# Projection stage of a graph and mixture-of-experts layer: a row-sum operand moved from SBUF to PSUM, the other PSUM banks single

## The chip, the cores and the metric

The kernel runs on one core of a Trainium2 chip. The metric is the device time of one execution in microseconds. The core has TensorE (PE in the rows, its weight loads PEld), VectorE (DVE), ScalarE (ACT), GpSimd (POOL) and the queue of SyncE (SP), from which the DMAs named here are issued. SBUF is the on-chip memory that all of them use; PSUM holds what TensorE writes, here in 8 banks of 512 float32 columns on 128 partitions.

## The reference

The input is x (2048 x 256, float32) and adj (2048 x 2048, int32). Two layers follow one another, each with a residual. Cut to what the first stage of the kernel computes:

```python
n  = layernorm(x)
s  = adj @ n[:, 0]                           # one weighted sum per row of adj
s  = where(sum(adj, axis=1) > 0, s, 0)       # one plain sum per row of adj
x1 = x + relu(n @ w_self.T + s[:, None] * sum(w_neigh, axis=1)[None, :])
n2 = layernorm(x1)
q, k, v = n2 @ Wq + bq, n2 @ Wk + bk, n2 @ Wv + bv
```

Then come attention of 8 heads over 2048 rows, a layer norm, the choice of one of 8 experts for each row, and that expert's two matrix products with a GELU between them. Nothing after q, k and v is touched by the change.

## The kernel before

Four stages run one after the other, with a barrier between them: projection (`phase_project`, the first 121 us of 874), attention, routing, experts. The change is in the first alone.

The projection works on 16 row tiles of 128 rows (`NT`), and from the second norm on in 8 pairs of tiles (`PAIRS`). Ahead of the loop, the first column of the normalised x is spread over all partitions: VectorE builds four blocks of diagonals (L274), TensorE multiplies each by a matrix of ones (L327) into one PSUM bank each, the two banks `ps_t` and the two banks `ps_g`, and ScalarE copies the four banks into the SBUF tile `xn0` (L404, 128 x 2048). VectorE, TensorE and, by its order, ScalarE begin the loop only when the last of these copies is there (`N_SPREAD`, L279, L329, L445).

In the loop each engine has its own written order, and semaphores join them. For row tile t:

- **SyncE** loads the adj tile of 1 MB into a ring of six (L150 to L154). Tile t + 6 waits until both sums over tile t are done. In the same queue stand the stores of the split keys and queries (L179), which wait for GpSimd's `split`, and those of x1 and n2 (L184, L187).
- **GpSimd** makes the normalised tile (`normalise`, L197) two tiles ahead. For each pair it makes the second norm (`second_norm`, L203 and twice L206) and splits four chunks of keys and queries into high and low half-precision parts (`split`, L213 and L215).
- **TensorE** transposes the normalised tile (`turn`, L337), multiplies it with w_self (`own`, L346), transposes the pair's second norm (`second`, L356), and makes the values (`values`, L366) and four chunks of keys and queries (`queries_keys`, L378). One instruction of the program is several matmul records in the trace: `own` or one chunk is 4, `values` is 8.
- **ScalarE** sums each adj tile (`count`, L413) and copies out of PSUM what TensorE made: `keep_xn` (L420), `keep_xn2` (L428), `keep_values` (L433), `keep_qk` (L442).
- **VectorE** makes the weighted sum over the adj tile against `xn0` (`sum_row`, L285, one pass over 2048 columns), and then, for the tile before, `finish` (L289): it needs ScalarE's count (L293) and TensorE's `own` product (L295), adds the residual (L298) and takes the statistics of the second norm (L301 to L306, the last two only for odd tiles).

`made_at(t)` (L137) says which chunks TensorE makes in round t: for even t from 4 on chunk 0 of pair (t - 4)/2, for odd t chunks 1, 2 and 3 of that pair. `second` of pair p stands in round 2p + 3, `values` in round 2p + 4, the splits of pair p in rounds 2p + 5 and 2p + 6.

The eight PSUM banks are: two `ps_t`, two `ps_g`, two `ps_q` (keys and queries), one `ps_y` (transposes of the second norm) and one `ps_v` (values). With two banks TensorE may write one while the other is read: `own(t)` waits for the `finish` of tile t - 2, and a chunk waits for the copy of the chunk two before it.

Of the kernel before, what the change touches and what calls it, by code (L numbers as in the profile page):

```python
# [4 lines left out]
F32 = mybir.dt.float32  # L5
# [7 lines left out]
P = 128  # L13
N = 2048
# [8 lines left out]
GT = 4  # L23
# [51 lines left out]
def phase_project(nc, T, dr):  # L75
# [8 lines left out]
    with ExitStack() as ctx:  # L84
# [9 lines left out]
        ident, v_all = T["ident"], T["v_all"]  # L94
        x_all, xn2_all = sb("x_all", [P, NT, D]), sb("xn2_all", [P, NT, D])
        adj_b = sb("adj_b", [P, RING, N], I32)
        xn0 = sb("xn0", [P, N])
        junk_v, junk_a = sb("junk_v", [P, N]), sb("junk_a", [P, N])
        ones = sb("ones_a", [P, P])
        ws, wn = sb("ws", [P, KC, D]), sb("wn", [P, KC, D])  # L100
# [14 lines left out]
        qk16 = sb("qk16", [P, KEPT, 2, PW], F16)  # L115
        diag = junk_v[:, :].rearrange("p (t q) -> p t q", t=NT)

        ps_t, ps_g, ps_q = ([ps(f"ps_{w}{n}") for n in range(2)] for w in "tgq")
        ps_y, ps_v = ps("ps_y2"), ps("ps_v")

        x_in, w_in, b_in, qkv_in = [sem(f"x_in{g}") for g in range(NG)], {w: sem(f"{w}_in") for w in ("wn", "ws")}, sem("b_in"), sem("qkv_in")
        adj_in = [sem(f"adj_in{r}") for r in range(RING)]
# [9 lines left out]
        rows_stored, qk_stored = sem("rows_stored"), [sem(f"qk_stored{n}") for n in range(KEPT)]  # L132
        block = ctx.enter_context(nc.Block())

        N_SPREAD = NG + 2

        def made_at(t):  # L137

# [104 lines left out]
        def _(dve):  # L243
# [23 lines left out]
            for h in range(2):  # L267
# [4 lines left out]
                for g in range(h * NG // 2, (h + 1) * NG // 2):  # L272
# [3 lines left out]
                                            ALU.mult).then_inc(xn0_diag, 1)  # L276
                nc.vector.scalar_tensor_tensor(nmr[:, part], mean[:, part], -1.0, rstd[:, part], ALU.mult,
                                               ALU.mult).then_inc(x_scaled, 1)
            dve.wait_ge(spread_out, N_SPREAD)  # L279

            def sum_row(t):
                if t:
# [6 lines left out]
            def finish(t):  # L289
                one = slice(t, t + 1)  # L290
                dve.wait_ge(adj_summed, t + 1)
                dve.wait_ge(adj_counted, t + 1)
                link(nc.vector.scalar_tensor_tensor(sg_col[:, one], r_col[:, one], 0.0, s_col[:, one], ALU.is_gt, ALU.mult))  # L293
                dve.wait_ge(self_done, t + 1)
                nc.vector.scalar_tensor_tensor(z_b[:, :], wn_bc[:, :], sg_col[:, one], ps_g[t % 2][:, 0:D],  # L295
                                               ALU.mult, ALU.add).then_inc(z_done, 1)
# [17 lines left out]
        @block.tensor  # L314
        def _(pe):
            pe.wait_ge(consts, 3)
            pe.wait_ge(w_in["ws"], 16)
            for kc in range(KC):
                for dc in range(KC):
                    last = nc.tensor.transpose(ps_y[:, kc * D + dc * P:kc * D + (dc + 1) * P],  # L320
                                               ws[:, dc, kc * P:(kc + 1) * P], ident[:, :])
            last.then_inc(spread, 1)
            pe.wait_ge(wn_diag_s, 1)
            nc.tensor.matmul(ps_v[:, 0:D], ones[:, :], wn_diag[:, :, :], start=True, stop=True).then_inc(spread, 1)
            for g, bank in enumerate((*ps_t, *ps_g)):
                pe.wait_ge(xn0_diag, g + 1)
                nc.tensor.matmul(bank[:, :], ones[:, :], diag[:, g * GT:(g + 1) * GT, :], start=True,  # L327
                                 stop=True).then_inc(spread, 1)
            pe.wait_ge(spread_out, N_SPREAD)  # L329
            pe.wait_ge(qkv_in, 16 * 3)  # L330

            def turn(t):
                pe.wait_ge(xn_ready, t + 1)
                if t >= 2:
                    pe.wait_ge(xnt_ready, t - 1)
                for kc in range(KC):
                    last = nc.tensor.transpose(ps_t[t % 2][:, kc * P:(kc + 1) * P], xn_b[:, t % 2, kc * P:(kc + 1) * P],  # L337
                                               ident[:, :])
                last.then_inc(xn_turned, 1)

            def own(t):
                pe.wait_ge(xnt_ready, t + 1)
                if t >= 2:
                    pe.wait_ge(z_done, t - 1)
                for kc in range(KC):
                    last = nc.tensor.matmul(ps_g[t % 2][:, 0:D], xnt_b[:, t % 2, kc, :], ws_t[:, kc, :],  # L346
                                            start=kc == 0, stop=kc == KC - 1)
                last.then_inc(self_done, 1)

            def second(p):  # L350
                pe.wait_ge(xn2_ready, 2 * p + 2)
                if p:
                    pe.wait_ge(xn2t_kept, p)
                for i in range(2):
                    for kc in range(KC):
                        last = nc.tensor.transpose(ps_y[:, (2 * i + kc) * P:(2 * i + kc + 1) * P],  # L356
                                                   xn2_all[:, 2 * p + i, kc * P:(kc + 1) * P], ident[:, :])
                last.then_inc(xn2_turned, 1)

            def values(p):  # L360
                pe.wait_ge(xn2t_kept, p + 1)
                if p:
                    pe.wait_ge(v_out, p)
                for i in range(2):
                    for kc in range(KC):
                        last = nc.tensor.matmul(ps_v[:, i * D:(i + 1) * D], xn2_t[:, p % 2, kc, i * P:(i + 1) * P], wv[:, kc, :],  # L366
                                                start=kc == 0, stop=kc == KC - 1)
                last.then_inc(v_done, 1)

            def queries_keys(p, c):  # L370
                n = NCH * p + c
                name, part = CHUNKS[c]
                w = wq if name == "qh" else wk
                pe.wait_ge(xn2t_kept, p + 1)
                if n >= 2:
                    pe.wait_ge(qk32_ready, n - 1)
                for kc in range(KC):
                    last = nc.tensor.matmul(ps_q[n % 2][:, 0:PW], w[:, kc, part * P:(part + 1) * P], xn2_t[:, p % 2, kc, :],  # L378
                                            start=kc == 0, stop=kc == KC - 1)
                last.then_inc(qk_done, 1)  # L380

            turn(0)
            for t in range(NT + 4):
                if t + 1 < NT:
                    turn(t + 1)
                if t < NT:
                    own(t)
                for p, c in made_at(t):
                    queries_keys(p, c)
                p, odd = divmod(t - 3, 2)  # L390
                if odd == 0 and 0 <= p < PAIRS:
                    second(p)
                if odd and 0 <= p < PAIRS:
                    values(p)

        @block.scalar
        def _(act):
            act.wait_ge(spread, 1)
            nc.scalar.activation(ws_t[:, :, :].rearrange("p a b -> p (a b)"), ps_y[:, :], ACT.Copy).then_inc(spread_out, 1)
            act.wait_ge(spread, 2)  # L400
            nc.scalar.activation(wn_bc[:, :], ps_v[:, 0:D], ACT.Copy).then_inc(spread_out, 1)
            for g, bank in enumerate((*ps_t, *ps_g)):
                act.wait_ge(spread, g + 3)
                nc.scalar.activation(xn0[:, g * GW:(g + 1) * GW], bank[:, :], ACT.Copy).then_inc(spread_out, 1)  # L404
            act.wait_ge(b_in, 32)
            for w in ("qh", "kh"):
                nc.scalar.activation(b_col[w][:, :], b_in_col[w][:, :], ACT.Copy, scale=QS).then_inc(spread_out, 1)
# [8 lines left out]
            def keep_xn(t):  # L416
                act.wait_ge(xn_turned, t + 1)
                if t >= 2:
                    act.wait_ge(self_done, t - 1)
                nc.scalar.activation(xnt_b[:, t % 2, :, :].rearrange("p a b -> p (a b)"), ps_t[t % 2][:, 0:D],  # L420
                                     ACT.Copy).then_inc(xnt_ready, 1)

            def keep_xn2(p):
# [12 lines left out]
            def keep_qk(p, c):  # L436
                n = NCH * p + c
                name, part = CHUNKS[c]
                act.wait_ge(qk_done, n + 1)
                if n >= KEPT:  # L440
                    act.wait_ge(qk_split, n - KEPT + 1)
                nc.scalar.activation(qk32[:, n % KEPT, :], ps_q[n % 2][:, 0:PW], ACT.Identity, bias=b_col[name][:, part:part + 1],  # L442
                                     scale=QS).then_inc(qk32_ready, 1)

            act.wait_ge(spread_out, N_SPREAD + 2)  # L445
            keep_xn(0)
            for t in range(NT + 4):
                if t < NT:
                    count(t)
                if t + 1 < NT:  # L450
                    keep_xn(t + 1)
                for p, c in made_at(t):
                    keep_qk(p, c)
                p, odd = divmod(t - 3, 2)
                if odd == 0 and 0 <= p < PAIRS:
                    keep_xn2(p)
                if odd and 0 <= p < PAIRS:
                    keep_values(p)

# [935 lines left out]
```

## Time and profile before

| What | Value |
|---|---|
| Time, median of 3 runs | 874.37 us (873.55 to 877.24) |
| The profiled execution: its own time | 876.14 us |
| The profiled execution: its span, first to last instruction | 874.4 us |
| Busy in the whole span: PE, DVE, ACT, POOL | 748.3, 569.0, 465.6, 558.0 us |
| Projection stage in the span | 0 to about 121 us |

The shares over the whole span say little about the projection, since attention and experts have other limits. It has to be read from rows of the first 121 us alone. In the rows "x2" after a name is the number of instructions merged into the row, and the arrow in brackets names what ended the idle time ahead of an instruction.

### The profile page before, as it was taken

What the parts mean: (1) busy time and instruction counts of PE and PEld (TensorE: products, weight loads), DVE (VectorE), ACT (ScalarE), POOL (GpSimd) and SP (SyncE); (2) the same over time, 40 slices, a digit from 0 to 9 for tenths busy, and PEclk for the clock granted to TensorE, in tenths of its full rate; (3) what the DMA queues carried; (4) which work ended last, traced back from release to release, by engine and by line L of the source; (5) the groups of instructions that cost most, each with busy time, mean ns of one, the idle gap of its engine ahead of it and who ended that gap; (6) DMA issues with size and microseconds to landing.
All of it is one profiled execution on the core that took longest, in us unless ns stands there. A gap on an engine that the chain in (4) does not pass through costs nothing. (4 is left out here: it accounts for less than half of the span.)

```text
span 874.4 us, 14553 instructions
## 1 busy us (share of the span) xinstructions
PE 748.3 (86%) x5083; PEld 339.4 (39%) x5083; DVE 569.0 (65%) x919; ACT 465.6 (53%) x939; POOL 558.0 (64%) x380
## 2 busy tenths in 40 slices
PE   3586958999999999999999999999757846999996
PEld 1465731222222222222222222222115635999885
DVE  5987619777767777777776777777115663565553
ACT  1565621766667666667666667666720104444441
POOL 2699951787878878788887878878844301333331
PEclk9799975999999999999999999999977758999998
DMA  9885342121211212112121111211116216676660
GB/s 336 312 259 187 117 137 55 49 63 32 70 46 34 80 33 64 51 35 79 32 65 51 38 59 50 64 33 38 45 46 185 90 31 247 245 256 241 233 247 15
DMA packets 64695, 95.07 MB, mean 109 GB/s; under 512 B 11884, under 2 KB 51760, under 8 KB 62448
## 3 DMA queue, kind: packets, MB, share of 16 engines
q1 hardware_dynamic: 61680, 86.00, 30.0%
q0 software_dynamic: 2944, 8.14, 3.2%
q8 instruction: 42, 0.69, 0.3%
q14 instruction: 29, 0.24, 0.1%
HBM read 55.24 MB, written 15.61 MB: 81 GB/s over the span
## 5 line engine op out<-in xcount | busy, mean ns | idle before, releaser
L724 ACT ACTIVATE p_ring<-ps_e 128x512 f32<-128x512 f32 x512 | 285.3, 600 | 187.1 <-PE ps_e L678 184.9
L741 DVE TENSOR_REDUCE max_part<-ps_m 128x1 f32<-128x1024 f32 x256 | 309.0, 1220 | 116.2 <-PE ps_m L617 115.0
L594 POOL TENSOR_TENSOR pair_sum<-p_ring 128x1024 f32<-128x1024 f32 x128 | 298.7, 2353 | 113.2 <-PE ps_d L648 94.4
L678 PE MATMUL ps_e<-q_st,k_st 98*128 98x512 f16 x512 | 197.8, 389 | 22.1 <-ACT p_ring L724 15.1
L617 PE MATMUL ps_m<-k_st,q_st 96*128 96x512 f16 x512 | 200.3, 399 | 11.3 <-DMA q_st<-qh_scratch 8.9
L678 PEld LDWEIGHTS ps_e<-q_st,k_st 98*128 98x128 f16 x512 | 49.0, 97 | 251.5 <-ACT p_ring L724 165.3
L635 PE MATMUL ps_o<-p_ring,v_all 128*32 128x512 f32 x1024 | 136.4, 605 | 1.0 <-ACT p_ring L724 1.0
L1269 ACT ACTIVATE hid<-ps_h,b_b 128x128 f32<-128x128 f32 x184 | 52.7, 370 | 71.6 <-DVE b_b L1287 49.8
L1182 POOL DMA_INDIRECT out<-out_b,to_row x23 | 25.4, 1105 | 94.7 <-DVE out_b L1311 93.1
L648 PE MATMUL ps_d<-pair_sum,ones_b 128*32 128x512 f32 x512 | 67.5, 599 | 2.3 <-POOL pair_sum L594 2.3
L617 PEld LDWEIGHTS ps_m<-k_st,q_st 96*128 96x128 f16 x512 | 49.9, 100 | 41.4 <-DVE max_part L741 13.7
L1207 PE MATMUL ps_h<-th,w1h_b 128*128 128x128 f16 x368 | 51.1, 221 | 6.1 <-DVE tl L1281 3.8
L1207 PE MATMUL ps_h<-th,w1l_b 128*128 128x128 f16 x368 | 51.2, 221 | 0.0
L1207 PE MATMUL ps_h<-tl,w1h_b 128*128 128x128 f16 x368 | 51.1, 221 | 0.0
L1213 PE MATMUL ps_y<-w2h,hid_l 128*128 x184 | 50.2, 273 | 0.0
L1213 PE MATMUL ps_y<-w2h,hid_h 128*128 x184 | 50.2, 273 | 0.0
L1213 PE MATMUL ps_y<-w2l,hid_h 128*128 x184 | 50.2, 273 | 0.0
L765 DVE RECIPROCAL inv<-ps_d 128x128 f32<-128x128 f32 x32 | 30.0, 936 | 25.0 <-PE ps_d L657 25.0
L635 PEld LDWEIGHTS ps_o<-p_ring,v_all 128*32 128x32 f32 x1024 | 20.1, 108 | 54.4 <-ACT p_ring L724 28.3
L1176 POOL DMA_INDIRECT tok<-hx_scratch,from_row x23 | 22.6, 981 | 28.0 <-POOLq L811 21.3
L285 DVE CUSTOM_DVE_ANT_0 junk_v<-adj_b,xn 128x2048 f32<-128x2048 int32 x16 | 37.6, 2352 | 3.9 <-ACT xn L404 3.4
L1296 DVE TENSOR_SCALAR hid_h<-hid 128x512 f16<-128x512 f32 x46 | 19.5, 424 | 31.0 <-ACT hid L1269 29.8
(190 smaller groups left out, 1020.7 us busy)
## 6 DMA issues: line engine op xcount, KB each, us to landing
adj_b<-in_adj SPq DMA_DIRECT2D x16, 1024.0 KB, 8.1
stage<-in_W SPq DMA_DIRECT2D x32, 512.0 KB, 3.8
w1h_b<-w1h SPq DMA_DIRECT2D x23, 512.0 KB
w1l_b<-w1l SPq DMA_DIRECT2D x23, 512.0 KB
k_st<-kh_scratch SPq DMA_DIRECT2D x24, 128.0 KB, 2.6
q_st<-qh_scratch SPq DMA_DIRECT2D x96, 32.0 KB, 2.4
x_all<-in_x SPq DMA_DIRECT2D x4, 512.0 KB, 5.5
kh_scratch<-qk SPq DMA_DIRECT2D x32, 64.0 KB, 2.0
```

What stands on the lines that cost most here:

```text
L285: nc.vector.tensor_tensor_reduce(out=junk_v[:, :], in0=adj_b[:, t % RING, :], in1=xn0[:, :], scale=1.0, scalar=0.0, op0=ALU.mult, op1=ALU.add,
L594: nc.gpsimd.tensor_tensor(pair_sum[:, g % 2, :, :], tiles[:, 0:2, :], tiles[:, 2:4, :], ALU.add).then_inc(pairs_added, 1)
L617: m = nc.tensor.matmul(ps_m[j // 2 % 2][:, j % 2, :], q_st[0:QW, c, (j // NG) * P:(j // NG + 1) * P], k_st[0:QW, head % 2, (j % NG) * GW:( ...
L635: m = nc.tensor.matmul(ps_o[i * HD:(i + 1) * HD, :], v_all[:, KG * g + i, u // NG, :], p_ring[:, n % RING, i, :], start=g == 0, stop=g == ...
L648: m = nc.tensor.matmul(ps_d[i * HD:(i + 1) * HD, :], ones[:, :], pair_sum[:, i // 2, i % 2, :], start=half == 0, stop=half == 1, skip_grou ...
L678: nc.tensor.matmul(ps_e[j % 2][:, :], k_st[0:QM, head % 2, j * P:(j + 1) * P], q_st[0:QM, c, :], start=True, stop=True).then_inc(scores_do ...
L724: nc.scalar.activation(p_ring[:, n % RING, j % KG, :], ps_e[j % 2][:, :], ACT.Exp, scale=SCALE / MS).then_inc(probs_ready, 1)
L741: nc.vector.tensor_reduce(max_part[:, i:i + 1], ps_m[i % 2][:, :, :].rearrange("p a k -> p (a k)"), AX.X, ALU.max).then_inc(pair_max, 1)
L765: nc.vector.reciprocal(inv[:, :], ps_s[:, P:2 * P]).then_inc(inv_ready, 1)
L1207: return nc.tensor.matmul(ps_h[f // HALF][:, (f % HALF) * P:(f % HALF + 1) * P], w1_b[w][:, s % 2, kc, f * P:(f + 1) * P], x[:, s % 2, kc ...
L1213: return nc.tensor.matmul(ps_y[s % 2][:, 0:D], hid16[x][:, s % KEPT, f * P:(f + 1) * P], T[w][:, bass.ds(e, 1), f, :].rearrange("p a d -> ...
L1269: last = nc.scalar.activation(hid[:, f, :], ps_h[half][:, (f % HALF) * P:(f % HALF + 1) * P], ACT.Gelu_apprx_tanh, bias=b1_b[:, s % 2, f:f ...
```

## The change

`xn0` becomes a PSUM tensor of four banks. TensorE writes the spread column there once, and VectorE's `sum_row` reads it there; the four copies of ScalarE are gone. Four banks are left for all else: `ps_t`, `ps_g` and `ps_q` are one each, and `ps_y` and `ps_v` are the same bank. So each use now waits for the reader of the use just before it. The orders of TensorE and ScalarE are rewritten to place other work between two uses of a bank.

```diff
-        xn0 = sb("xn0", [P, N])
...
-        ps_t, ps_g, ps_q = ([ps(f"ps_{w}{n}") for n in range(2)] for w in "tgq")
-        ps_y, ps_v = ps("ps_y2"), ps("ps_v")
+        ps_t, ps_g, ps_q = (ps(f"ps_{w}1")[:, 0:D] for w in "tgq")
+        ps_y = ps_v = ps("ps_yv")
+        xn0 = ctx.enter_context(nc.psum_tensor("xn0", [P, N], F32))
...
-        N_SPREAD = NG + 2
+        N_COPIED = 2
...
-            dve.wait_ge(spread_out, N_SPREAD)
+            dve.wait_ge(spread_out, N_COPIED)
+            dve.wait_ge(spread, NG + 2)
...
-            for g, bank in enumerate((*ps_t, *ps_g)):
+            for g in range(NG):
                 pe.wait_ge(xn0_diag, g + 1)
-                nc.tensor.matmul(bank[:, :], ones[:, :], diag[:, g * GT:(g + 1) * GT, :], start=True,
+                nc.tensor.matmul(xn0[:, g * GW:(g + 1) * GW], ones[:, :], diag[:, g * GT:(g + 1) * GT, :], start=True,
                                  stop=True).then_inc(spread, 1)
-            pe.wait_ge(spread_out, N_SPREAD)
+            pe.wait_ge(spread_out, N_COPIED)
...
             def turn(t):
                 pe.wait_ge(xn_ready, t + 1)
-                if t >= 2:
-                    pe.wait_ge(xnt_ready, t - 1)
+                if t:
+                    pe.wait_ge(xnt_ready, t)
...
             def own(t):
                 pe.wait_ge(xnt_ready, t + 1)
-                if t >= 2:
-                    pe.wait_ge(z_done, t - 1)
+                if t:
+                    pe.wait_ge(z_done, t)
...
             def second(p):
                 pe.wait_ge(xn2_ready, 2 * p + 2)
                 if p:
-                    pe.wait_ge(xn2t_kept, p)
+                    pe.wait_ge(v_out, p)
...
             def values(p):
                 pe.wait_ge(xn2t_kept, p + 1)
-                if p:
-                    pe.wait_ge(v_out, p)
...
             def queries_keys(p, c):
...
-                if n >= 2:
-                    pe.wait_ge(qk32_ready, n - 1)
+                if n:
+                    pe.wait_ge(qk32_ready, n)
...
             turn(0)
             for t in range(NT + 4):
+                made = made_at(t)
+                if t < NT:
+                    own(t)
+                if made:
+                    queries_keys(*made[0])
                 if t + 1 < NT:
                     turn(t + 1)
-                if t < NT:
-                    own(t)
-                for p, c in made_at(t):
-                    queries_keys(p, c)
+                if len(made) > 1:
+                    queries_keys(*made[1])
                 p, odd = divmod(t - 3, 2)
                 if odd == 0 and 0 <= p < PAIRS:
                     second(p)
+                if len(made) > 2:
+                    queries_keys(*made[2])
                 if odd and 0 <= p < PAIRS:
                     values(p)
...
-            for g, bank in enumerate((*ps_t, *ps_g)):
-                act.wait_ge(spread, g + 3)
-                nc.scalar.activation(xn0[:, g * GW:(g + 1) * GW], bank[:, :], ACT.Copy).then_inc(spread_out, 1)
...
             keep_xn(0)
+            count(0)
             for t in range(NT + 4):
-                if t < NT:
-                    count(t)
+                made = made_at(t)
+                if made:
+                    keep_qk(*made[0])
                 if t + 1 < NT:
                     keep_xn(t + 1)
-                for p, c in made_at(t):
-                    keep_qk(p, c)
+                if len(made) > 1:
+                    keep_qk(*made[1])
                 p, odd = divmod(t - 3, 2)
                 if odd == 0 and 0 <= p < PAIRS:
                     keep_xn2(p)
+                if len(made) > 2:
+                    keep_qk(*made[2])
+                if t + 1 < NT:
+                    count(t + 1)
                 if odd and 0 <= p < PAIRS:
                     keep_values(p)
```

## Rows read from the trace of the kernel before

**Rows 1.** Busy time by stretch: time (instructions) per engine, granted clock, DMA share, GB/s.

```profile
22.00:60.00 38.00, 24.95 (x106) 19.38 (x106) 36.21 (x66) 23.69 (x40) 30.26 (x25) 0.87 0.82 277
60.00:100.00 40.00, 32.12 (x138) 26.50 (x139) 29.56 (x51) 24.26 (x40) 38.45 (x46) 0.87 0.53 174
```

**Rows 2.** Waits from 22 to 125 us: total us, times, longest us.

```profile
PE ps_y L356 <- POOL xn_all L206: 13.1, 4, 4.8
...
DVE sg_col L293 <- ACT junk_a L413: 10.0, 5, 4.7
```

**Rows 3.** Timeline, VectorE beside GpSimd: start us, us, instruction.

```profile
82.19 2.29 DVE L285 CUSTOM_DVE_ANT_0 junk_v<-adj_b,xn 128x2048 f32<-128x2048 int32 x1
82.36 3.08 POOL L206 TENSOR_SCALAR xn_all<-x_all,minus_mean,rs 128x256 f32<-128x256 f32 x2
...
89.66 0.48 DVE L295 SCALAR_TENSOR_TENSOR z_b<-wn_bc,sg_col,ps_g 128x256 f32<-128x256 f32 x1
89.69 0.67 POOL L215 TENSOR_TENSOR qk<-qk 128x256 f16<-128x256 f32 x1
...
102.42 1.09 POOL L206 TENSOR_SCALAR xn_all<-x_all,minus_mean,rs 128x256 f32<-128x256 f32 x2
```

**Rows 4.** Timeline around the start of the loop.

```profile
19.68 1.88 PE L327 MATMUL ps_g<-junk_v,ones_a 128*128 128x512 f32 x4
...
21.60 0.60 ACT L404 ACTIVATE xn<-ps_g 128x512 f32<-128x512 f32 x1 [0.26 <-PE ps_g L327]
...
22.23 2.29 DVE L285 CUSTOM_DVE_ANT_0 junk_v<-adj_b,xn 128x2048 f32<-128x2048 int32 x1 [3.35 <-ACT xn L404]
```

**Rows 5.** Timeline of VectorE, from tile 2 to tile 15.

```profile
29.04 2.29 DVE L285 CUSTOM_DVE_ANT_0 junk_v<-adj_b,xn 128x2048 f32<-128x2048 int32 x1
...
31.45 0.48 DVE L295 SCALAR_TENSOR_TENSOR z_b<-wn_bc,sg_col,ps_g 128x256 f32<-128x256 f32 x1
31.97 0.42 DVE L298 SCALAR_TENSOR_TENSOR x_all<-z_b,x_all 128x256 f32<-128x256 f32 x1
...
37.49 2.39 DVE L285 CUSTOM_DVE_ANT_0 junk_v<-adj_b,xn 128x2048 f32<-128x2048 int32 x1
...
60.26 2.28 DVE L285 CUSTOM_DVE_ANT_0 junk_v<-adj_b,xn 128x2048 f32<-128x2048 int32 x1
...
97.57 2.28 DVE L285 CUSTOM_DVE_ANT_0 junk_v<-adj_b,xn 128x2048 f32<-128x2048 int32 x1
...
100.43 0.48 DVE L295 SCALAR_TENSOR_TENSOR z_b<-wn_bc,sg_col,ps_g 128x256 f32<-128x256 f32 x1
```

**Rows 6.** Timeline of TensorE and GpSimd at the stage's end.

```profile
106.31 1.13 PE L378 MATMUL ps_q<-xn_t,wk 128*128 128x256 f32 x4 [0.69 <-ACT xn_t L428]
107.28 1.89 PE L366 MATMUL ps_v<-wv,xn_t 128*128 128x256 f32 x8
109.00 1.03 PE L378 MATMUL ps_q<-xn_t,wq 128*128 128x256 f32 x4
...
119.86 0.67 POOL L215 TENSOR_TENSOR qk<-qk 128x256 f16<-128x256 f32 x1
```

**Rows 7.** Timeline, TensorE behind a long wait, and beside ScalarE behind a short one.

```profile
85.50 1.11 PE L356 MATMUL ps_y<-ident,xn_all 128*128 128x128 f32 x4 [4.84 <-POOL xn_all L206]
...
95.22 0.47 ACT L442 ACTIVATE qk<-ps_q,qh_bs 128x256 f32<-128x256 f32 x1
...
95.84 1.10 PE L378 MATMUL ps_q<-xn_t,wq 128*128 128x256 f32 x4 [0.50 <-ACT qk L442]
...
96.98 0.47 ACT L442 ACTIVATE qk<-ps_q,qh_bs 128x256 f32<-128x256 f32 x1 [0.92 <-PE ps_q L378]
```

**Rows 8.** Busy time by stretch, as rows 1, behind the long wait and without one.

```profile
85.50:90.00 4.50, 4.50 (x14) 3.84 (x15) 0.73 (x2) 2.76 (x4) 4.17 (x9) 0.50 0.18 51
...
71.00:81.00 10.00, 8.25 (x40) 6.62 (x40) 8.50 (x15) 7.12 (x13) 9.67 (x12) 1.00 0.59 192
```

**Rows 9.** All uses of the adj tiles: DMA from issue to landing.

```profile
DMA to landing us min/median/max: 4.7/8.1/16.0
```

More of the change, by code:

```diff
@@ L294, in finish @@
                 dve.wait_ge(self_done, t + 1)
-                nc.vector.scalar_tensor_tensor(z_b[:, :], wn_bc[:, :], sg_col[:, one], ps_g[t % 2][:, 0:D],
+                nc.vector.scalar_tensor_tensor(z_b[:, :], wn_bc[:, :], sg_col[:, one], ps_g,
                                                ALU.mult, ALU.add).then_inc(z_done, 1)
@@ L323, in _ @@
             pe.wait_ge(wn_diag_s, 1)
-            nc.tensor.matmul(ps_v[:, 0:D], ones[:, :], wn_diag[:, :, :], start=True, stop=True).then_inc(spread, 1)
-            for g, bank in enumerate((*ps_t, *ps_g)):
+            nc.tensor.matmul(ps_q, ones[:, :], wn_diag[:, :, :], start=True, stop=True).then_inc(spread, 1)
+            for g in range(NG):
                 pe.wait_ge(xn0_diag, g + 1)
-                nc.tensor.matmul(bank[:, :], ones[:, :], diag[:, g * GT:(g + 1) * GT, :], start=True,
+                nc.tensor.matmul(xn0[:, g * GW:(g + 1) * GW], ones[:, :], diag[:, g * GT:(g + 1) * GT, :], start=True,
                                  stop=True).then_inc(spread, 1)
-            pe.wait_ge(spread_out, N_SPREAD)
+            pe.wait_ge(spread_out, N_COPIED)
             pe.wait_ge(qkv_in, 16 * 3)
@@ L333, in turn @@
                 pe.wait_ge(xn_ready, t + 1)
-                if t >= 2:
-                    pe.wait_ge(xnt_ready, t - 1)
+                if t:
+                    pe.wait_ge(xnt_ready, t)
                 for kc in range(KC):
-                    last = nc.tensor.transpose(ps_t[t % 2][:, kc * P:(kc + 1) * P], xn_b[:, t % 2, kc * P:(kc + 1) * P],
+                    last = nc.tensor.transpose(ps_t[:, kc * P:(kc + 1) * P], xn_b[:, t % 2, kc * P:(kc + 1) * P],
                                                ident[:, :])
@@ L342, in own @@
                 pe.wait_ge(xnt_ready, t + 1)
-                if t >= 2:
-                    pe.wait_ge(z_done, t - 1)
+                if t:
+                    pe.wait_ge(z_done, t)
                 for kc in range(KC):
-                    last = nc.tensor.matmul(ps_g[t % 2][:, 0:D], xnt_b[:, t % 2, kc, :], ws_t[:, kc, :],
+                    last = nc.tensor.matmul(ps_g, xnt_b[:, t % 2, kc, :], ws_t[:, kc, :],
                                             start=kc == 0, stop=kc == KC - 1)
@@ L374, in queries_keys @@
                 pe.wait_ge(xn2t_kept, p + 1)
-                if n >= 2:
-                    pe.wait_ge(qk32_ready, n - 1)
+                if n:
+                    pe.wait_ge(qk32_ready, n)
                 for kc in range(KC):
-                    last = nc.tensor.matmul(ps_q[n % 2][:, 0:PW], w[:, kc, part * P:(part + 1) * P], xn2_t[:, p % 2, kc, :],
+                    last = nc.tensor.matmul(ps_q, w[:, kc, part * P:(part + 1) * P], xn2_t[:, p % 2, kc, :],
                                             start=kc == 0, stop=kc == KC - 1)
@@ L400, in _ @@
             act.wait_ge(spread, 2)
-            nc.scalar.activation(wn_bc[:, :], ps_v[:, 0:D], ACT.Copy).then_inc(spread_out, 1)
-            for g, bank in enumerate((*ps_t, *ps_g)):
-                act.wait_ge(spread, g + 3)
-                nc.scalar.activation(xn0[:, g * GW:(g + 1) * GW], bank[:, :], ACT.Copy).then_inc(spread_out, 1)
+            nc.scalar.activation(wn_bc[:, :], ps_q, ACT.Copy).then_inc(spread_out, 1)
             act.wait_ge(b_in, 32)
@@ L419, in keep_xn @@
                     act.wait_ge(self_done, t - 1)
-                nc.scalar.activation(xnt_b[:, t % 2, :, :].rearrange("p a b -> p (a b)"), ps_t[t % 2][:, 0:D],
+                nc.scalar.activation(xnt_b[:, t % 2, :, :].rearrange("p a b -> p (a b)"), ps_t,
                                      ACT.Copy).then_inc(xnt_ready, 1)
@@ L441, in keep_qk @@
                     act.wait_ge(qk_split, n - KEPT + 1)
-                nc.scalar.activation(qk32[:, n % KEPT, :], ps_q[n % 2][:, 0:PW], ACT.Identity, bias=b_col[name][:, part:part + 1],
+                nc.scalar.activation(qk32[:, n % KEPT, :], ps_q, ACT.Identity, bias=b_col[name][:, part:part + 1],
                                      scale=QS).then_inc(qk32_ready, 1)
-            act.wait_ge(spread_out, N_SPREAD + 2)
+            act.wait_ge(spread_out, N_COPIED + 2)
             keep_xn(0)
+            count(0)
             for t in range(NT + 4):
-                if t < NT:
-                    count(t)
+                made = made_at(t)
+                if made:
+                    keep_qk(*made[0])
                 if t + 1 < NT:
                     keep_xn(t + 1)
-                for p, c in made_at(t):
-                    keep_qk(p, c)
+                if len(made) > 1:
+                    keep_qk(*made[1])
                 p, odd = divmod(t - 3, 2)
```

## The prediction

> **What bounds the kernel now.** The change touches only the projection, so I read the trace from 0 to 121 us: first the busy time by stretch, then the waits, then the timeline of each engine.
>
> From 22 to 60 us VectorE is busy 36.21 of 38.00 us. From 60 to 100 us it falls to 29.56 of 40.00, and GpSimd is busy 38.45 of 40.00, TensorE 32.12, ScalarE 24.26 [rows 1]. So VectorE sets the pace first, and GpSimd after it. The waits say how that reaches VectorE: TensorE waits 13.1 us for GpSimd's second norm, and VectorE waits 10.0 us for ScalarE's count [rows 2], because in ScalarE's order the count of tile t + 1 stands behind `keep_xn2`, which waits for TensorE's `second`, which waits for GpSimd.
>
> The timeline shows why GpSimd is full. The two `xn2` instructions take 1.09 us at 102.42, but 3.08 us at 82.36, where VectorE's row sum runs from 82.19 to 84.48 [rows 3]. A GpSimd instruction that meets a row sum stands until it ends: 3.08 - 1.09 = 1.99 us. Seven row sums begin between 60 and 100 us, 13.9 us of GpSimd's 38.45. An instruction of VectorE that reads one tensor from SBUF and one from PSUM doesn't do that: the split of 0.67 us at 89.69 keeps that time all through VectorE's L295 at 89.66, which reads `wn_bc` and `ps_g` [rows 3], and four later splits that meet no row sum take 0.67 us too.
>
> The row sum begins at 29.04, 37.49 and 60.26 us: 8.45 us for two tiles nearly undisturbed, and (60.26 - 29.04)/7 = 4.46 us for one on the mean of the first stretch. From 60.26 to 97.57 it is 37.31/6 = 6.22 us per tile [rows 5]. What can be won is mostly there: 1.76 us on each of six tiles, 10.6 us.
>
> **The change, part by part.**
>
> *Four copies gone.* The last ends at 21.60 + 0.60 = 22.20 and the first row sum starts at 22.23; TensorE's last spreading matmul ends at 19.68 + 1.88 = 21.56 [rows 4]. The row sum can start at 21.6: 0.6 us won. Ends: 0 (if the next adj tiles land late: a tile takes 4.7 to 16.0 us from issue to landing [rows 9]) and 0.7.
>
> *The row sum reads PSUM.* No row shows this instruction so. L295, with one operand in PSUM, takes 0.48 us for 256 columns, L298 with both in SBUF 0.42 [rows 5]: 0.06 us more for each instruction, 16 x 0.06 = 1.0 us. Ends: 0, and 0.06 us for every 256 columns, 0.5 us for each row sum, 7.7 us in all. I take 0.06, a fixed cost, since the difference lies at the start of an instruction. Against it: a row sum can no longer be held up by GpSimd either (2.39 against 2.29 us in rows 5), which gives back about as much. So I keep 4.46 us per tile as VectorE's pace.
>
> *GpSimd set free.* Its work from 60 to 100 us is 38.45 - 13.9 = 24.5 us, for some 6.4 tiles: 3.8 us per tile, below 4.46. Then second norm, `second`, `keep_xn2` and the count come in time, and VectorE is next in line. Nearest row for the freeing: L215 beside L295 [rows 3]; ends: 1.99 us per row sum and 0.
>
> The Trainium skill, "SBUF — State Buffer", says that VectorE and GpSimd lock a shared pair of ports for a whole instruction, VectorE when it has two SBUF inputs. A row sum with one SBUF input would then leave GpSimd alone, also at 2048 columns, where no row here shows it; without that rule the gain would hang on L295's 256 columns alone.
>
> *Single banks, in the loop.* `own(t)` now waits for L295 of tile t - 1, not t - 2, so TensorE runs round by round with VectorE. The whole round of TensorE stands behind that wait. A chunk of keys or queries waits for the copy of the one before. Its round trip: 1.03 us for the matmuls [rows 6], 0.04 to the copy (95.84 + 1.10 to 96.98), 0.47 for the copy, 0.15 back (95.22 + 0.47 to 95.84) [rows 7], 1.69 us. Issue of four matmuls without a wait is half of 109.00 - 107.28 = 1.72, so 0.86 us [rows 6]; transposes are half as wide: `turn` 0.22, `second` 0.43. An odd round is `own` 0.86, then chunks 1, 2, 3 at one round trip each, `turn` and `second` inside the gaps: 0.86 + 1.69 + 1.69 + 0.86 = 5.1 us. An even round is 0.86 + 0.86 + 0.22 + 1.72 = 3.66 us. The pair is 8.8 us against VectorE's 8.9. TensorE hides behind VectorE, but by a hair: cost 0 in the loop, with 0 and 0.5 us per tile as ends. The upper end is a pair of 9.9 us, if ScalarE's copy is late by 0.5 us on both round trips because a count or `keep_values` stands ahead of it. ScalarE's own busy time is no bound (24.26 of 40).
>
> *Pace.* VectorE starts at 21.6. Tiles 0 and 1 take 29.04 - 22.23 = 6.8 us, tiles 2 to 14 take 13 x 4.46 = 58.0, so row sum 15 starts at 86.4. L295 of tile 14 follows 100.43 - 97.57 = 2.86 us later [rows 5], at 89.2 us. Before it was at 100.43: 11.2 us won. By the undisturbed pair plus 0.06 per row sum it is 4.29 per tile and 13.4 us; by 0.5 us more per tile, 4.7 us.
>
> *Tail.* From L295 of tile 14 all waits for TensorE. Before, the last split ends at 119.86 + 0.67 = 120.53, 20.1 us after 100.43 [rows 5, 6]. Now: 0.6 us to `own(15)`; 5.9 us of round 15 to chunk 0 of pair 6 (0.86 and three round trips); then for one pair 0.86 + 0.11 (start to issue) + 1.72 + 3 x 1.69 = 7.7 us; then for the last pair up to its chunk 3, 7.7 - 1.69 = 6.0 us; then matmuls, copy and two splits, 1.07 + 0.04 + 0.47 + 0.1 + 1.07 = 2.75 us. Together 22.9 us: 2.8 us lost. Before, chunk 0 to `values` to chunk 1 was 2.69 us with no round trips ahead of the next chunk [rows 6]. Ends: 1 and 4 us.
>
> *SyncE's queue* waits for splits that come earlier, and refills six tiles ahead, 26 us of pace against at most 16.0 us to land [rows 9]: nothing. At 4.46 us per tile the adj loads are some 235 GB/s, less than the 277 GB/s of the first stretch [rows 1].
>
> **The sum.** 11.2 - 2.8 = 8.4 us (the 0.6 is inside 11.2). Of the profiled execution's own 876.14 us that leaves 867.7; it was 1.8 us above the median of the runs, 874.37, and against that the forecast is 866.0 us. The later stages keep their length.
>
> **The rivals.**
>
> *The round trips set the pace.* Single banks make the pair 9.9 us, 0.5 us more per tile: 4.7 - 2.8 = 1.9 us won, 872.5 us. For it: only 0.1 us lies between TensorE's pair and VectorE's. Against it: `own(t)` is needed 3.9 us after it can start, so a late round is absorbed once or twice.
>
> *The change doesn't free GpSimd.* If the row sum holds GpSimd from PSUM too, the pace of 6.22 stays: 0.6 won, 2.8 lost, 876.6 us. Only L295's shortness speaks for it.
>
> *Slower: the clock.* Behind a wait of 4.84 us TensorE's granted clock was 0.50 from 85.5 to 90 us, its lower level of 1.2 GHz (the transposes at 85.50 took 1.11 us); with short waits of 0.5 to 1.1 us between 71 and 81 us it stayed 1.00, the 2.4 GHz [rows 7, 8]. `own(t)` now stops TensorE in every round. Were the clock low through a pair, 7.7 us of issue would be 15.4: 6.5 us more than VectorE's 8.9. It decides from one and a third such pairs on; with three, 19.5 - 8.4 = 11.1 us lost, 885.5 us. Against it: TensorE idles only about 0.1 to 1.2 us at a time here, as where it stayed high.
>
> The Trainium skill, "TensorE: Matmul & The Clock Gate" (A second HAM failure mode), tells of a kernel whose small idle gaps between groups, from cycling through PSUM banks, kept dropping the clock; that is this rival, and the stretch from 71 to 81 us disagrees so far.
>
> **How the numbers follow.** Forecast 0.72 (own range 863.5 to 869.5: pace 4.35 to 4.65, tail 2 to 4), round trips 0.14, no freeing 0.06, clock 0.08. The range that holds 8 in 10 is 863 to 872 us: the forecast's and part of the first rival's. About 0.5%, 4.4 us, is what a measurement tells from no change. Faster by more than that: nearly all of the forecast and a quarter of the first rival, 0.74. Within it: the rest of these two, and no freeing, 0.17. Slower: the clock, and a little, 0.09.
>
> **What would show it.** After: GpSimd's instructions keep 0.40, 0.67 and 1.09 us also beside L285 (or the freeing fails); L285 about 2.35 us; row sums 4.3 to 4.7 us apart up to the last; no wait of VectorE for the count above 1 us; the first row sum at 21.6; L404 gone; the wait of a chunk for `keep_qk` near 0.6 us, twice a pair; last split near 112. The forecast is wrong if row sums stand above 4.8 us apart, if granted clock is 0.5 past 45 us, or if the tail behind tile 14 is over 24 us.

## The result, and the profile after

| | before | changed |
|---|---|---|
| Time, median of 13 runs beside each other | 875.0 us | 867.81 us (863.96 to 872.13) |
| Ratio to before, 95% interval | | 0.9925 (0.9909 to 0.9941) |
| The profiled execution: span | 874.4 us | 866.1 us |
| First row sum starts | 22.23 us | 22.98 us |
| L295 (now L296) of tile 14 | 100.43 us | 91.18 us |
| Last split ends | 120.53 us | 114.78 us |
| First instruction behind the barrier | 123.11 us | 117.46 us |
| From there to the end | 751.3 us | 748.6 us |

The changed kernel is 0.75% faster, some 6.6 us by the ratio. The forecast was 866.0 us in a range of 863 to 872. In the profiled executions 8.3 us are gone, but only 5.65 of them in the projection. The other 2.65 us lie in stages whose instructions are the same, and are within what these stages vary by from one execution to another (below).

Busy time by stretch in the changed kernel, columns as in [rows 1]:

```profile
22.00:60.00 38.00, 28.45 (x108) 21.38 (x107) 34.55 (x61) 23.32 (x36) 17.05 (x30) 0.78 0.77 278
60.00:100.00 40.00, 36.28 (x172) 29.24 (x172) 33.34 (x68) 29.96 (x51) 30.48 (x56) 1.00 0.67 213
...
28.00:46.00 18.00, 13.13 (x36) 9.68 (x37) 17.17 (x35) 8.77 (x13) 4.44 (x8) 0.53 0.72 268
...
46.00:90.00 44.00, 40.72 (x197) 32.99 (x196) 40.84 (x76) 33.82 (x57) 34.84 (x63) 1.00 0.73 238
```

GpSimd was busy 38.45 of 40 us between 60 and 100 us [rows 1] and is now busy 30.48, with more instructions (56 against 46). From 46 to 90 us TensorE is busy 40.72 and VectorE 40.84 of 44 us: two engines side by side are nearly full, as the prediction said. In this stretch VectorE waited 1.1 us for ScalarE's count and never for TensorE, so it is VectorE that sets the pace. The third row belongs to the clock, below.

GpSimd's groups of the changed kernel from 22 to 122 us (busy us, mean ns, idle time and who ended it):

```profile
L215 POOL TENSOR_TENSOR qk<-qk 128x256 f16<-128x256 f32 x32 | 21.5, 673 | 2.6
L213 POOL CAST qk<-qk 128x256 f16<-128x256 f32 x32 | 13.1, 411 | 13.4 <-ACT qk L443 9.9 <-DMA kh_scratch<-qk 3.3
L206 POOL TENSOR_SCALAR xn_all<-x_all,minus_mean,rs 128x256 f32<-128x256 f32 x16 | 9.1, 579 | 0.8
L197 POOL TENSOR_SCALAR xn_b<-x_all,rstd,nmr 128x256 f32<-128x256 f32 x14 | 8.4, 600 | 20.9 <-PE ps_t L338 20.9
```

The same four groups before:

```profile
L215 POOL TENSOR_TENSOR qk<-qk 128x256 f16<-128x256 f32 x32 | 27.4, 857 | 2.6
L213 POOL CAST qk<-qk 128x256 f16<-128x256 f32 x32 | 21.7, 679 | 1.8 <-ACT qk L442 1.8
L197 POOL TENSOR_SCALAR xn_b<-x_all,rstd,nmr 128x256 f32<-128x256 f32 x14 | 16.0, 1147 | 2.8 <-PE ps_t L337 2.7
L206 POOL TENSOR_SCALAR xn_all<-x_all,minus_mean,rs 128x256 f32<-128x256 f32 x16 | 13.2, 834 | 0.8
```

As many instructions, 78.3 us before and 52.1 after. With the second norm's two-column power (L203, 9.8 and 5.6 us) that is 88.1 against 57.7, so 30.4 us less, on the mean 1.9 us for each of 16 row sums. And GpSimd now waits for the others: 20.9 us for `turn`, 9.9 for `keep_qk`.

Waits in the changed kernel from 22 to 118 us, as [rows 2]:

```profile
PE ps_g L347 <- DVE z_b L296: 7.9, 4, 3.4
PE ps_q L377 <- ACT qk L443: 7.7, 18, 0.7
...
DVE sg_col L294 <- ACT junk_a L414: 1.6, 2, 1.1
```

VectorE's wait for the count is 1.6 us instead of 10.0, and the 13.1 us that TensorE waited for the second norm are gone. In their place stand the two waits of the single banks, together 15.6 us: `own` for VectorE and chunks for their copies. The four waits of `own` lie outside the stretch from 46 to 90 us; there TensorE waited for copies alone, 3.3 us in ten waits of at most 0.4 us.

Timeline of the changed kernel, for [rows 3 to 6]:

```profile
16.55 6.29 PE L328 MATMUL xn<-junk_v,ones_a 128*128 128x512 f32 x8 [3.51 <-DVE junk_v L274]
...
22.98 2.29 DVE L286 CUSTOM_DVE_ANT_0 junk_v<-adj_b,xn 128x2048 f32<-128x2048 int32 x1 [3.99 <-issue]
...
28.34 1.77 PE L347 MATMUL ps_g<-ws_t,xnt_b 128*128 128x256 f32 x4 [3.39 <-DVE z_b L296]
...
29.37 2.29 DVE L286 CUSTOM_DVE_ANT_0 junk_v<-adj_b,xn 128x2048 f32<-128x2048 int32 x1
...
46.26 2.29 DVE L286 CUSTOM_DVE_ANT_0 junk_v<-adj_b,xn 128x2048 f32<-128x2048 int32 x1
...
58.88 0.67 POOL L215 TENSOR_TENSOR qk<-qk 128x256 f16<-128x256 f32 x1
...
58.96 0.60 DVE L294 SCALAR_TENSOR_TENSOR sg_col<-r_col,s_col 128x1 f32<-128x1 f32 x1
...
79.18 0.67 POOL L215 TENSOR_TENSOR qk<-qk 128x256 f16<-128x256 f32 x1
...
79.24 0.63 DVE L307 TENSOR_SCALAR ve<-mv 128x2 f32<-128x2 f32 x1
...
88.78 2.29 DVE L286 CUSTOM_DVE_ANT_0 junk_v<-adj_b,xn 128x2048 f32<-128x2048 int32 x1
...
88.96 0.40 POOL L213 CAST qk<-qk 128x256 f16<-128x256 f32 x1 [0.36 <-ACT qk L443]
...
89.44 0.68 POOL L215 TENSOR_TENSOR qk<-qk 128x256 f16<-128x256 f32 x1
...
90.07 0.70 POOL L203 TENSOR_TENSOR rs<-ve,minus_half 128x2 f32<-128x2 f32 x1
...
91.18 0.48 DVE L296 SCALAR_TENSOR_TENSOR z_b<-wn_bc,sg_col,ps_g 128x256 f32<-128x256 f32 x1
...
97.99 1.10 PE L377 MATMUL ps_q<-xn_t,wk 128*128 128x256 f32 x4 [0.66 <-ACT qk L443]
...
105.85 1.10 PE L377 MATMUL ps_q<-xn_t,wk 128*128 128x256 f32 x4 [0.66 <-ACT qk L443]
...
114.11 0.67 POOL L215 TENSOR_TENSOR qk<-qk 128x256 f16<-128x256 f32 x1
```

Three GpSimd instructions run through the row sum of tile 15 at their undisturbed lengths. Row sums 2 to 15 stand (88.78 - 29.37)/13 = 4.57 us apart, where it was (97.57 - 29.04)/13 = 5.27 us. The mean hides two parts: 4.22 us up to the row sum at 46.26 and (88.78 - 46.26)/9 = 4.72 us behind it. In the second part small instructions of VectorE last as long as the split of GpSimd that they meet: L294 at 58.96 and L307 at 79.24 each end within 0.02 us of the split's end. From L296 of tile 14 to the end of the last split it is 23.6 us, and one pair of the tail takes 105.85 - 97.99 = 7.86 us.

### The profile page after: what moved, and what is told of

Same layout as the page of the kernel before. It is cut to its first block and busy times, and to the rows that moved or that the text cites. A ratio compares the mean times of both kernels' runs of the same rounds, so it can differ in the third digit from the quotient of the medians.

```text
span 866.1 us, 14545 instructions
## 1 busy us (share of the span) xinstructions
PE 747.4 (86%) x5083; PEld 336.7 (39%) x5083; DVE 566.3 (65%) x919; ACT 463.3 (53%) x935; POOL 528.6 (61%) x380
## 5 line engine op out<-in xcount | busy, mean ns | idle before, releaser
L1189 POOL DMA_INDIRECT out<-out_b,to_row x23 | 25.4, 1105 | 94.2 <-DVE out_b L1318 92.6
L642 PEld LDWEIGHTS ps_o<-p_ring,v_all 128*32 128x32 f32 x1024 | 20.1, 108 | 54.0 <-ACT p_ring L731 27.5
```

What stands on the lines that cost most here:

```text
L642: m = nc.tensor.matmul(ps_o[i * HD:(i + 1) * HD, :], v_all[:, KG * g + i, u // NG, :], p_ring[:, n % RING, i, :], start=g == 0, stop=g == ...
L1189: pool.indirect_dma_start(dr["out"], bass.IndirectOffsetOnAxis(ap=T["to_row"][:, s:s + 1], axis=0), out_b[:, s % 2, :], None, bounds_check ...
```

## The experiments

Theory: the gain is GpSimd set free by the PSUM operand, and the orders are what keeps the single banks from eating it. Rivals: the orders bring the gain by themselves, or the missing copies do. All ratios are to the kernel before, run on the same chip as the experiment (its medians in the three groups of runs were 872.9, 875.0 and 873.72 us, so ratios are compared below, not medians). "Barrier" is the start of the first instruction behind it, as in the table above, and "rest" the time from there to the end; "tail" is the time from the start of L296 (L295 before, other numbers in some kernels) of tile 14 to the end of the last split.

| kernel | row sum reads | banks | orders | median us | ratio (95%) | L295/L296 of tile 14 | tail | barrier | rest |
|---|---|---|---|---|---|---|---|---|---|
| before | SBUF | double | old | 875.0 | 1 | 100.43 | 20.1 | 123.11 | 751.3 |
| orders alone | SBUF | double | new | 872.47 | 0.9983 (0.9955 to 1.0012) | 100.04 | 21.5 | 124.17 | 748.7 |
| sum from SBUF | SBUF | single | new | 878.92 | 1.0056 (1.0026 to 1.0085) | 100.12 | 23.6 | 126.30 | 747.9 |
| old orders | PSUM | single | old | 876.11 | 1.0021 (0.9994 to 1.0049) | 98.91 | 25.2 | 126.67 | 746.9 |
| ScalarE's old | PSUM | single | TensorE's new | 878.42 | 1.0032 (1.0008 to 1.0057) | 98.05 | 25.1 | 126.39 | 750.4 |
| TensorE's old | PSUM | single | ScalarE's new | 872.17 | 0.9972 (0.9949 to 0.9996) | 95.16 | 25.4 | 123.14 | 747.0 |
| changed | PSUM | single | new | 867.81 | 0.9925 (0.9909 to 0.9941) | 91.18 | 23.6 | 117.46 | 748.6 |
| changed, again | PSUM | single | new | 868.18 | 0.9927 (0.9909 to 0.9945) | 91.74 | 23.6 | 117.92 | 749.9 |
| matmuls ahead | PSUM | single | new | 865.34 | 0.9893 (0.9856 to 0.9930) | 87.59 | 23.6 | 113.77 | 750.1 |
| free banks in tail | PSUM | single, tail free | new | 862.31 | 0.9863 (0.9826 to 0.9900) | 90.59 | 18.6 | 111.73 | 748.4 |
| both | PSUM | single, tail free | new | 860.16 | 0.9837 (0.9806 to 0.9869) | 88.25 | 19.0 | 109.80 | 750.4 |
| both, one tensor | PSUM | single, tail free | new | 859.91 | 0.9842 (0.9824 to 0.9859) | 87.08 | 19.9 | 109.57 | 748.6 |

**The row sum back in SBUF.**

```diff
+        xn0_s = sb("xn0_s", [P, N])
...
-                nc.vector.tensor_tensor_reduce(out=junk_v[:, :], in0=adj_b[:, t % RING, :], in1=xn0[:, :], scale=1.0,
+                nc.vector.tensor_tensor_reduce(out=junk_v[:, :], in0=adj_b[:, t % RING, :], in1=xn0_s[:, :], scale=1.0,
...
+            for g in range(NG):
+                act.wait_ge(spread, g + 3)
+                nc.scalar.activation(xn0_s[:, g * GW:(g + 1) * GW], xn0[:, g * GW:(g + 1) * GW],
+                                     ACT.Copy).then_inc(spread_out, 1)
```

> The changed kernel with one thing undone: ScalarE again copies the four spread banks into SBUF and the row sum reads that copy; the single banks and the new orders stay. Theory (the gain is GpSimd set free by the PSUM operand): GpSimd instructions that meet a row sum take 2 us more again, row sums of tiles 9 to 15 stand 5.5 to 6.5 us apart, the last split ends at 121 to 125 us, and the time is that of the kernel before or up to 4 us more, 874 to 879 us. Rival (the new orders or the missing copies make the gain): last split at 114 to 117 us, 867 to 869 us.

878.92 us, ratio 1.0056: the whole gain is gone and more. The timeline of this kernel around a second norm:

```profile
69.34 2.29 DVE L286 CUSTOM_DVE_ANT_0 junk_v<-adj_b,xn_s 128x2048 f32<-128x2048 int32 x1
69.83 2.78 POOL L207 TENSOR_SCALAR xn_all<-x_all,minus_mean,rs 128x256 f32<-128x256 f32 x2
...
72.66 0.66 PE L357 MATMUL ps_yv<-ident,xn_all 128*128 128x128 f32 x4 [1.00 <-POOL xn_all L207]
```

Here is the chain of the old kernel again: the row sum holds `xn2` (2.78 us for two), TensorE waits for it. With the same banks and orders, the operand's memory and ScalarE's four copies ahead of the loop are all that differs, and L296 of tile 14 moves from 100.12 to 91.18 us. Counted from the first row sum on, where the copies are over, it is 9.3 us, since this kernel's started 0.4 us sooner (22.60 us). That is the freeing, shown by itself.

**The old orders.** TensorE's and ScalarE's loops as before, all else changed.

> The changed kernel with TensorE's and ScalarE's orders of before; PSUM operand and single banks stay. Theory (the orders only cover the round trips of single banks): chunks 1, 2 and 3 wait for each other with nothing between, a pair is 9.6 us or more where it is 9.1 now, and the tail is 1 to 2 us longer; 3 to 5 us are lost, 870 to 873 us. Rival (the orders make no difference, VectorE sets the pace anyway): 867 to 869 us.

876.11 us, ratio 1.0021: 8.4 us lost against the changed kernel by the ratios, where 3 to 5 were expected. Row sums stand 5.11 us apart on the mean and the tail is 1.6 us longer. GpSimd is free here too (27.22 us busy from 60 to 100 us), and nothing is left of the gain. So with single banks the new orders are no trimming: the change gains nothing without them.

**The new orders alone**, on the kernel before.

> The kernel before with only the new orders of TensorE and ScalarE; double banks, row sum from SBUF. Theory: GpSimd stays held by the row sums and bounds the second half of the stage; within 2 us of before, 873 to 877 us. Rival (the orders bring part of the gain by letting the count come earlier): 869 to 872 us.

872.47 us, ratio 0.9983, no difference that can be told from none (the kernel before took 872.9 us beside it). The interval leaves the orders at most 0.45%, and in the profiled execution the stage ends 1.1 us later than before. With double banks and GpSimd as bound the orders by themselves don't make the gain; the rival falls.

**Which order.** ScalarE's order of before alone, then TensorE's alone. Shown is the first; the second undoes TensorE's loop of "The change" in the same way:

```diff
-            count(0)
             for t in range(NT + 4):
-                made = made_at(t)
-                if made:
-                    keep_qk(*made[0])
+                if t < NT:
+                    count(t)
                 if t + 1 < NT:
                     keep_xn(t + 1)
...
+                for p, c in made_at(t):
+                    keep_qk(p, c)
```

> The changed kernel with ScalarE's order of before and TensorE's new one. Theory (what the old orders cost was ScalarE's count of 1.9 us standing between a product and its copy, which TensorE now waits for): most of the old orders' loss is here, row sums 4.9 to 5.2 us apart, 871 to 876 us. Rival (it was TensorE's order, chunks back to back): 867 to 869.5 us.

> The changed kernel with TensorE's order of before and ScalarE's new one. Theory (the count is what costs): 1 to 3 us lost, since the transposes no longer fill the gaps between chunks, row sums 4.6 to 4.8 us apart, tail 24.5 to 25.5 us, 868.5 to 871 us. Rival (TensorE's order is what costs): 4 us or more lost, 872 us or more.

ScalarE's old order costs 1.0032 - 0.9925 = 1.07%, 9.4 us, as much as both old orders together within the intervals. Its 878.42 us is above the range expected (871 to 876), its row sums, 5.01 us apart, are inside theirs. TensorE's costs 0.47%, 4.1 us: 872.17 us is above the 868.5 to 871 of the theory and at the lower end of what its rival gave (4 us or more), with row sums 4.85 us apart and a tail of 25.4 us. So ScalarE's order is the larger part, as expected, and TensorE's matters more than expected. The timeline of the kernel with ScalarE's old order, ScalarE beside TensorE:

```profile
68.63 1.90 ACT L414 ACTIVATE junk_a<-adj_b 128x2048 f32<-128x2048 int32 x1
...
68.80 1.03 PE L377 MATMUL ps_q<-xn_t,wq 128*128 128x256 f32 x4
...
70.79 0.47 ACT L443 ACTIVATE qk<-ps_q,qh_bs 128x256 f32<-128x256 f32 x1
...
71.41 1.10 PE L377 MATMUL ps_q<-xn_t,wk 128*128 128x256 f32 x4 [1.36 <-ACT qk L443]
```

The chunk is ready at 68.80 + 1.03 = 69.83 us, but the count that started at 68.63 holds ScalarE until 70.6, and `keep_xn` follows, so the copy comes at 70.79 and the next chunk at 71.41: a round trip of 2.61 us. In the changed kernel it is 1.68 to 1.76. With two banks that delay hid behind the other bank. The prediction had this mechanism as its first rival, for the new orders: a copy that is late because a count stands ahead of it. They mostly avoid it by placing the count last, and the old ones run into it.

**The free banks in the tail.** From round 15 on the last row sum is done, and the four banks of the spread column are free.

```diff
+        FREE = NCH * 5 + 1
+        def q_bank(n):
+            return ps_q if n < FREE else xn0[:, (n - FREE) % 3 * GW:(n - FREE) % 3 * GW + PW]
+        def v_bank(p):
+            return ps_v[:, :] if p < PAIRS - 2 else xn0[:, 3 * GW:4 * GW]
...
-                if n:
-                    pe.wait_ge(qk32_ready, n)
+                if 0 < n < FREE:
+                    pe.wait_ge(qk32_ready, n)
+                elif n >= FREE + 3:
+                    pe.wait_ge(qk32_ready, n - 2)
```

> The changed kernel, but from round 15 on, when the last row sum has been made, keys and queries rotate over three of the four banks of the spread column and the values of pairs 6 and 7 use the fourth. Theory (the tail behind tile 14 is a chain of single-bank round trips, 23.6 us): it falls to 18 to 20 us, the stage ends 3.5 to 5.5 us sooner, 863 to 864.5 us. Rival (GpSimd's splits and second norm set the tail, some 14 us of work plus waits): it falls by less than 1.5 us, 866.5 us or more.

862.31 us, ratio 0.9863, a little below the time expected. The tail is 18.6 us instead of 23.6, shorter than the 20.1 of before. The chunks, timeline of this kernel:

```profile
98.78 1.03 PE L390 MATMUL xn<-xn_t,wk 128*128 128x256 f32 x4
...
99.64 0.60 PE L366 MATMUL ps_yv<-ident,xn_all 128*128 128x128 f32 x4
...
100.08 1.03 PE L390 MATMUL xn<-xn_t,wq 128*128 128x256 f32 x4
```

Two chunks and the transposes between them start 1.30 us apart, with no wait. The tail was a chain of round trips.

**Matmuls ahead of the spreading.** The spreading ran 6.29 us from its first to its last matmul, where it had been 5.13 (16.43 to 21.56) before, and the row sum came late.

```diff
+            for _ in range(4):
+                nc.tensor.matmul(ps_g, ones[:, :], ws[:, 0, :], start=True, stop=True)
             for g in range(NG):
                 pe.wait_ge(xn0_diag, g + 1)
```

> The changed kernel with four extra matmuls of 256 columns (ones by w_self, the result is overwritten) on TensorE between the w_neigh sum and the spreading of the first column, where TensorE sits idle for 3.5 us. Theory (the spreading ran at the lower clock level, 5.3 us of matmuls, and so the first row sum came at 22.98 us and not at 21.6): the spreading takes 2.6 to 4 us, the first row sum starts at 20 to 21.3 us, and 1.5 to 2.5 us are won, 865 to 866.5 us. Rival (VectorE's diagonals or the landing of the first adj tile set the start): first row sum at 22 us or later, 867 us or more.

865.34 us, ratio 0.9893. Timeline of this kernel:

```profile
12.57 2.44 PE L327 MATMUL ps_g<-ws,ones_a 128*128 128x256 f32 x8
...
16.26 3.81 PE L330 MATMUL xn<-junk_v,ones_a 128*128 128x512 f32 x8 [1.25 <-DVE junk_v L274]
...
20.20 2.29 DVE L286 CUSTOM_DVE_ANT_0 junk_v<-adj_b,xn 128x2048 f32<-128x2048 int32 x1 [1.50 <-issue]
```

The same eight records take 3.81 us instead of 6.29, and the first row sum starts at 20.20 us instead of 22.98. The adj tiles have landed by then. The start was set by the pace of TensorE. That this pace was the lower clock level, as expected, isn't shown: the granted clock reads 1.00 from 16 to 22 us in the changed kernel. The ratio's interval overlaps that of the changed kernel, so the gain rests on the profiled execution, where the barrier comes 3.7 us sooner.

> The free banks of the spread column in the tail and the four extra matmuls ahead of it together. If the two places don't share a limit, the two gains add: the stage ends at 107 to 109 us, 860 to 862 us. If what the start wins is lost to late adj tiles or a slower pace in the loop, it is the time with the tail alone, 862 to 863.5 us.

860.16 us, ratio 0.9837. Relative to the changed kernel, the tail alone is worth 0.62%, the start alone 0.32%, both 0.88%: they add within their intervals, which are as wide as the start's share; in the profiled executions the start brings the barrier from 111.73 to 109.80 us. This is faster than both kernels of the case.

**One tensor less in VectorE's L294.**

```diff
-                link(nc.vector.scalar_tensor_tensor(sg_col[:, one], r_col[:, one], 0.0, s_col[:, one], ALU.is_gt, ALU.mult))
+                link(nc.vector.tensor_scalar(sg_col[:, one], r_col[:, one], 0.0, s_col[:, one], ALU.is_gt, ALU.mult))
```

> The kernel with the free banks in the tail and the four extra matmuls, and VectorE's L294 written with one tensor and two per-column scalars instead of two tensors (the same value). Its mean is 0.24 to 0.25 us where an undisturbed one takes 0.15. Theory (it waits for a GpSimd instruction because it reads two tensors from SBUF, and VectorE sets the pace): every one takes 0.15 to 0.17 us, row sums come 0.05 to 0.1 us closer, and 0.5 to 1.5 us are won on the version without it. Rival (TensorE's rounds of single-bank trips set the pace with VectorE, a pair 8.95 us): the instruction gets shorter and the pace stays, within 0.5 us of 860.2.

The instruction in the version without this edit, then with it (durations ns min/median/max):

```profile
L301 DVE SCALAR_TENSOR_TENSOR sg_col<-r_col,s_col x16: 154/160/601, 24.9 to 90.5; 128x1 f32<-128x1 f32 x16
```

```profile
L301 DVE TENSOR_SCALAR sg_col<-r_col,s_col x16: 208/209/214, 25.0 to 89.3; 128x1 f32<-128x1 f32 x16
```

The longest falls from 601 to 214 ns, so this form is no longer held; but each takes 0.05 us more than an undisturbed one did, which was not expected. 859.91 us, no difference in time. In the one profiled execution of each, the row sums do come closer, 4.44 us apart against 4.55, and L296 of tile 14 comes at 87.08 against 88.25 us; 0.9 us of that is gone in the tail (19.9 against 19.0 us). Two executions of the changed kernel differ as much (4.57 and 4.66 us, 91.18 and 91.74 us), so this is no proof either way. Nor is the theory's reason shown, that the instruction was held because it reads two tensors: L307, which reads one, is held too, as in the rows of the changed kernel above (0.63 us at 79.24, 0.17 undisturbed).

**The changed kernel again.**

> The changed kernel itself once more, beside the kernel before on the same chip. If the later stages of the profiled execution of before were long by chance (751.3 us from the barrier to the end, 748.6 after), the barrier comes again at 116.5 to 118.5 us, the rest is 747 to 751 us, and the ratio is 0.991 to 0.995.

868.18 us, ratio 0.9927, barrier at 117.92, rest 749.9 us. Over all profiled executions in the table the rest lies between 746.9 and 751.3 us; that of before, which is a single one, is the longest, and the others alone spread over 3.5 us. Its instructions are the same everywhere, and with the new orders alone on the kernel before it is 748.7 us, as in the changed kernel. So nothing shows the 2.65 us that the two first profiles differed by behind the barrier to be an effect of the change.

## Why the prediction was right, and where its steps missed

- **What bounds the kernel**: right. With the row sum's operand alone moved back to SBUF, `xn2` is held for 1.7 to 2.1 us again (two take 2.78 to 3.23 us instead of 1.09) and row sums stand 5.11 us apart on the mean.
- **GpSimd set free**: right in kind and size, 1.99 us per row sum forecast, 1.9 measured against the kernel before on the mean of all 16. The Trainium skill's rule on the shared ports ("SBUF — State Buffer", SBUF: two separate sides) holds here for 2048 columns too: no GpSimd instruction that met only a row sum from PSUM was longer for it (splits 0.67 to 0.68 us, casts 0.39 to 0.40).
- **The row sum from PSUM**: forecast 0.06 us more; measured 2.286 us at the median, against 2.292 in the kernel that reads the SBUF copy. The PSUM operand costs nothing here, and the longest is 2.289 instead of 2.522 us. The small difference between L295 and L298, from which the 0.06 was taken, doesn't carry over to it.
- **The start**: missed. Forecast 21.6 us, measured 22.98 and 22.39 us, where before it was 22.23. The step took the spreading's last matmul from the one profile of before, in which its last four records took 1.88 us. In the other executions without extra matmuls the eight records took from 5.5 to 6.6 us. The copies that are gone did win nearly what was forecast: from the last spreading matmul's end to the row sum it was 0.67 us and is 0.14. But that matmul ended at 22.84 us instead of 21.56. The extra matmuls show that it is the pace of TensorE; why it varies stays open.
- **The pace**: forecast 4.46 us, measured 4.57 and 4.66. The forecast took the mean of the old first stretch as VectorE's own pace. Measured are 4.22 us up to tile 6 and 4.72 from there, where single row sums stand up to 5.29 us apart (the forecast's own sign of being wrong, 4.8, is passed by four of the fifteen distances, though not by the mean). From 46.26 to 88.78 us VectorE's tiles take 4.4 us more than undisturbed ones would: 3.0 us of it are L294, L299, L306 and L307, which last longer than their shortest (up to 0.60, 0.80, 0.38 and 0.63 us) where they meet GpSimd, and 1.4 us are idle time, 1.07 of them one wait for ScalarE's count (at most 1 was forecast). The forecast counted such holding only as far as the old first stretch had it. TensorE's pair was to be 8.8 us and is 8.95 from `own` to `own` (52.23 to 61.18), but VectorE never waited for it there.
- **L296 of tile 14**: forecast 89.2, measured 91.18 us, so 9.25 us won instead of 11.2. Of the 2.0 us missing, 1.4 are the start and 13 x 0.11 = 1.4 the pace, less 0.4 by tiles 0 and 1 and 0.5 by the last L294, which was neither late nor held. These 0.9 us were not forecast, so that part of the agreement is luck.
- **The tail**: forecast 22.9 us, measured 23.6 in both profiles. One pair is 7.86 us where 7.7 was forecast. This is the loss that the change brings, 3.5 us against the 20.1 of before, and it can be taken back.
- **The sum**: 8.4 us forecast; 5.65 us in the stage, some 6.6 us by the ratio. The mechanism is the one forecast; the terms that were sized too well are the start (0.6 us won forecast, 0.75 and 0.16 lost), the pace, and by 0.7 us the tail.
- **The orders** stood in the prediction as cover at no cost. That was near enough for the new ones, but it hid how much hangs on them: 8.4 us with both old ones.
- **The clock rival** didn't come true, though its argument against was partly wrong. TensorE does wait longer than 1.2 us in the first rounds (3.39 us at tile 1), and the granted clock from 28 to 46 us is 0.53, almost all at 1.2 GHz. It shows no cost there: row sums 2 to 6 stand (46.26 - 29.37)/4 = 4.22 us apart, no more than the (46.22 - 29.04)/4 = 4.30 of before, and TensorE is busy only 13.13 of 18 us. From 46 to 90 us it is 1.00. The small gaps of cycling through single banks, of which the Trainium skill warned ("TensorE: Matmul & The Clock Gate", A second HAM failure mode), did not lower it here: it stayed at 2.4 GHz.

## What to carry to other kernels

A long VectorE instruction with two operands in SBUF can be paid for on GpSimd, as here: look for GpSimd rows that are longer by exactly its rest, and put one operand in PSUM if there is room. When that takes the second banks, write the copying engine's order so that no long instruction stands between a product and its copy, since each such instruction becomes a wait of TensorE. And give the banks back as soon as their first use is over: here that was worth nearly as much as the change itself.

## What the runs showed of the hardware beyond the forecast

- A VectorE row sum over 2048 columns takes the same time with one operand in PSUM as in SBUF (2.286 and 2.292 us at the median).
- An instruction of one column with two tensors takes 0.15 us and up to 0.60 us beside GpSimd; with one tensor and two per-column scalars 0.21 us and no more in any of 16. Two columns of one tensor with a constant (L307) take 0.17 us and up to 0.63 us beside GpSimd.
- GpSimd can hold a two-tensor instruction of VectorE, as a row sum from SBUF held GpSimd: the residual add took 0.80 us at 68.95 in the changed kernel, where it takes 0.42 undisturbed, while a split of GpSimd that began at 68.80 kept its 0.67 us.
- The granted clock reads 1.00 from 16 to 22 us in both kernels, yet the same eight matmul records of the spreading took 5.1 us in the one and 6.3 us in the other, and 3.8 us behind four matmuls more. This early in the execution the pace has to be read from the matmuls themselves.
